# Top-k attention: norms and choosing on GpSimd, head sums one step later, film product two steps back

## The diff under test

The two chained norms of a tile (x normalized, then normalized again) become two operations on GpSimd with two reciprocal deviations from one `pow` (`norm`, `rstd`). The gain and offset of the second norm are folded into the film weights in the preparation. GpSimd also negates the maxima and chooses the exponentials, in two operations at the end of its step. VectorE sums by head one step later, after the first round of the next tile. ScalarE keeps U by a copy. The film product of a tile is taken two steps later, behind the turn and the keys of the step, and its bias while the probabilities are awaited. The list of GpSimd is now unrolled over all 32 steps.

```diff
+    def rstd(e, t, s):
+
+        two, rs = k.veps[:, 0, 2 * s:2 * s + 2], k.rstd[:, 0, 2 * s:2 * s + 2]
+        e.wait_ge(ln_mv_done.sem, ln_mv_done.at(t + 1))
+        nc.gpsimd.tensor_tensor(two, k.mv[:, 0, s, 1:2].to_broadcast([P, 2]), k.eps2[:], ALU.add).then_inc(ln_ve_done.sem, 1)
+        e.wait_ge(ln_ve_done.sem, ln_ve_done.at(t + 1))
+        nc.gpsimd.tensor_tensor(rs, two, k.half[:, 0:2], ALU.pow).then_inc(ln_rstd_done.sem, 1)
+
+    def norm(e, t, s):
+
+        e.wait_ge(ln_rstd_done.sem, ln_rstd_done.at(t + 1))
+        if not (isinstance(t, int) and t < 2):
+            e.wait_ge(xt_full.sem, xt_full.at(t - 1))
+            e.wait_ge(u_kept.sem, u_kept.at(t - 1))
+        e.nop(nofuse=True)
+        nc.gpsimd.tensor_scalar(k.xn[:, s, 0, :], k.x[:, t, :], k.mv[:, 0, s, 0:1], k.rstd[:, 0, 2 * s:2 * s + 1],
+                                ALU.subtract, ALU.mult).then_inc(ln_out_done.sem, 1)
+        nc.gpsimd.tensor_scalar(XS[:, t, :], k.x[:, t, :], k.mv[:, 0, s, 0:1], k.rstd[:, 0, 2 * s + 1:2 * s + 2],
+                                ALU.subtract, ALU.mult).then_inc(b_out.sem, 1)
...
-    def keep_u(e, t, s):
...
+    def negate_max(e, t, s):
+        e.wait_ge(tk.sem, tk.at(16 * t + 2))
         e.nop(nofuse=True)
-        nc.gpsimd.tensor_copy(U[:, t, :], k.xn[:, s, 0, :]).then_inc(u_kept.sem, 1)
-
-    def rstd_u(e, t, s):
-
-        r, v = k.rstd[:, 0, s:s + 1], k.veps[:, 1, s:s + 1]
-        e.wait_ge(ln_rstd_done.sem, ln_rstd_done.at(t + 1))
-        nc.gpsimd.tensor_tensor(v, k.mv[:, 0, s, 1:2], r, ALU.mult).then_inc(b_step.sem, 1)
-        e.wait_ge(b_step.sem, b_step.at(3 * t + 1))
-        nc.gpsimd.tensor_tensor(v, v, r, ALU.mult).then_inc(b_step.sem, 1)
-        e.wait_ge(b_step.sem, b_step.at(3 * t + 2))
-        nc.gpsimd.tensor_tensor(v, v, k.eps[:, 0:1], ALU.add).then_inc(b_step.sem, 1)
-        e.wait_ge(b_step.sem, b_step.at(3 * t + 3))
-        nc.gpsimd.tensor_tensor(k.rstd[:, 1, s:s + 1], v, k.half[:, 0:1], ALU.pow).then_inc(b_rstd.sem, 1)
-
-    def norm_in(e, t):
-
-        e.wait_ge(b_out.sem, b_out.at(t + 1))
+        nc.gpsimd.tensor_scalar(nm[:, s, :], m8[:, 0, :, 0], -SCALE, None, ALU.mult).then_inc(nm_done.sem, 1)
+
+    def choose(e, t, s):
+
+        e.wait_ge(tk.sem, tk.at(16 * t + 16))
+        nc.gpsimd.tensor_scalar(flat(W2[:, s, :, :]), flat(W2[:, s, :, :]), TAKEN, None, ALU.is_equal).then_inc(c_step.sem, 1)
+        e.wait_ge(e_done.sem, e_done.at(t + 1))
+        e.wait_ge(c_step.sem, c_step.at(t + 1))
         e.nop(nofuse=True)
-        nc.gpsimd.tensor_tensor(XS[:, t, :], XS[:, t, :], rows[:, 0, :], ALU.mult).then_inc(l2_step.sem, 1)
-        e.wait_ge(l2_step.sem, l2_step.at(2 * t + 1))
-        e.nop(nofuse=True)
-        nc.gpsimd.tensor_tensor(XS[:, t, :], XS[:, t, :], rows[:, 1, :], ALU.add).then_inc(l2_step.sem, 1)
-
-    l2_step = sem("l2_step", 2 * TILES)
+        nc.gpsimd.tensor_tensor(flat(EX[:, s, :, :]), flat(W2[:, s, :, :]), flat(EX[:, s, :, :]), ALU.mult).then_inc(sel_done.sem, 1)
...
     def pool_step(e, t, s):
 
         o = 1 - s
+        negate_max(e, t, s)
         if more(t, 1):
             mask_scores(e, t + 1, o)
-        if more(t, 2):
-            keep_u(e, t + 2, s)
-        if more(t, 2):
-            norm_in(e, t + 2)
+        if more(t, 3):
+            norm(e, t + 3, o)
         if more(t, 2):
             e.wait_ge(v_full.sem, v_full.at(t + 1))
             e.nop(nofuse=True)
             ctx_copy(t + 2, s)
-        if more(t, 4):
-            rstd(e, ln_sems, t + 4, s, 0)
-            e.wait_ge(b_out.sem, b_out.at(t + 3))
-            rstd_u(e, t + 4, s)
-        if not (isinstance(t, int) and t == 0):
-            modulate(e, t - 1, o)
         if isinstance(t, int) and t < route.PAIRS:
             route.pool_pair(e, t)
+        if not (isinstance(t, int) and t < 2):
+            modulate(e, t - 2, s)
+        if more(t, 4):
+            rstd(e, t + 4, s)
+        choose(e, t, s)
...
+        for t in range(4):
+            rstd(e, t, t % 2)
+            if t < 3:
+                norm(e, t, t % 2)
         mask_scores(e, 0, 0)
-        late_tiles(e, lambda t, s: pool_step(e, t, s))
+        for t in range(TILES):
+            pool_step(e, t, t % 2)
+        modulate(e, TILES - 2, 0)
         modulate(e, TILES - 1, 1)
...
+        shift = EX.rearrange("p a h j -> p (a h j)")[:, 0:2 * D].rearrange("p (a d) -> p a d", a=2)
+        gain, beta = rows[:, 0, :], rows[:, 1, :]
+        V.tensor_tensor(shift[:, 0, :], wf[:, 0:D], beta, ALU.mult)
+        V.tensor_tensor(shift[0:1, 1, :], bf[0:1, 0:D], beta[0:1, :], ALU.mult).then_inc(prep.sem, 1)
+        e.wait_ge(prep.sem, prep.at(7))
+        once = (1.0 + EPS) ** -0.5
+        V.tensor_tensor(wf[:, D:2 * D], wf[:, D:2 * D], shift[:, 0, :], ALU.add)
+        V.tensor_tensor(bf[0:1, D:2 * D], bf[0:1, D:2 * D], shift[0:1, 1, :], ALU.add)
+        V.scalar_tensor_tensor(wf[:, 0:D], wf[:, 0:D], once, gain, ALU.mult, ALU.mult)
+        V.scalar_tensor_tensor(bf[0:1, 0:D], bf[0:1, 0:D], once, gain[0:1, :], ALU.mult, ALU.mult).then_inc(prep.sem, 1)
...
-        if r == 0:
-            V.tensor_scalar(nm[:, s, :], m8[:, 0, :, 0], -SCALE, None, ALU.mult).then_inc(nm_done.sem, 1)
...
         e.nop(nofuse=True)
         topk_round(e, t, s, 0)
+        if not (isinstance(t, int) and t == 0):
+            head_sums(e, t - 1, o)
         if isinstance(t, int) and 2 <= t < 16:
             e.wait_ge(before.sem, min(route.AHEAD + 2 * t - 2, TILES))
             e.nop(nofuse=True)
         if more(t, 4):
             stats_a(e, t + 4, s)
         topk_round(e, t, s, 1)
-        if more(t, 3):
-            e.wait_ge(u_kept.sem, u_kept.at(t + 2))
-            e.nop(nofuse=True)
-            e.wait_ge(xt_full.sem, xt_full.at(t + 2))
-            e.wait_ge(b_out.sem, b_out.at(t + 2))
-            norm_a(e, t + 3, o)
         topk_round(e, t, s, 2)
         if more(t, 4):
+            e.wait_ge(b_out.sem, b_out.at(t + 3))
             aggregate_a(e, t + 4, s)
         topk_round(e, t, s, 3)
-        e.wait_ge(e_done.sem, e_done.at(t + 1))
-        e.wait_ge(tk.sem, tk.at(16 * t + 16))
-
-        V.scalar_tensor_tensor(flat(EX[:, s, :, :]), flat(W2[:, s, :, :]), TAKEN, flat(EX[:, s, :, :]), ALU.is_equal, ALU.mult).then_inc(sel_done.sem, 1)
+
+    def head_sums(e, t, s):
+        V = nc.vector
         e.wait_ge(sel_done.sem, sel_done.at(t + 1))
+        e.nop(nofuse=True)
         V.tensor_reduce(sums[:, s, :], EX[:, s, :, :], AX.X, ALU.add).then_inc(n_step.sem, 1)
         e.wait_ge(n_step.sem, n_step.at(2 * t + 1))
         V.reciprocal(rec[:, s, :], sums[:, s, :]).then_inc(n_step.sem, 1)
...
         late_tiles(e, lambda t, s: dve_step(e, t, s))
+        head_sums(e, TILES - 1, 1)
         k.perturb(e)
...
     def act_step(e, t, s):
 
         o = 1 - s
-        film = not (isinstance(t, int) and t == 0)
+        chosen = not (isinstance(t, int) and t == 0)
+        if more(t, 2):
+            e.wait_ge(xt_full.sem, xt_full.at(t + 3))
+            nc.scalar.copy(k.xnT[:, s, 0:P], ps[:, 0, 0:P]).then_inc(xt_laid.sem, 1)
+            act_keys(e, t + 2, s)
+        if not (isinstance(t, int) and t < 2):
+            act_film(e, t - 2, s)
         if more(t, 1):
             act_scores(e, t + 1, o)
         e.wait_ge(v_full.sem, v_full.at(t + 1))
         nc.scalar.copy(vs[0:CTX, s, :, :].rearrange("p b d -> p (b d)"), ps[0:CTX, 4, 0:2 * D]).then_inc(v_laid.sem, 1)
-        if film:
+        if chosen:
             act_scale(e, t - 1, o)
         if more(t, 2):
-            e.wait_ge(xt_full.sem, xt_full.at(t + 3))
-            nc.scalar.copy(k.xnT[:, s, 0:P], ps[:, 0, 0:P]).then_inc(xt_laid.sem, 1)
-            act_keys(e, t + 2, s)
-        if film:
-            e.wait_ge(a_full.sem, a_full.at(t))
-            nc.scalar.copy(aT[0:CTX, o, :], ps[0:CTX, 5, 0:P]).then_inc(a_laid.sem, 1)
+            act_query(e, t + 2, s)
         e.wait_ge(nm_done.sem, nm_done.at(t + 1))
         for h in range(H):
             last = nc.scalar.activation(EX[:, s, h, :], W[:, s, h, :], ACT.Exp, bias=nm[:, s, h:h + 1], scale=SCALE)
         last.then_inc(e_done.sem, 1)
-        if film:
-            e.wait_ge(c_full.sem, c_full.at(t))
-            nc.scalar.copy(cT[:, o, :], ps[:, 6, 0:P]).then_inc(cT_laid.sem, 1)
-        if more(t, 2):
-            act_query(e, t + 2, s)
+        if chosen:
+            act_turned(e, t - 1, o)
         if more(t, 3):
-            act_norm_u(e, t + 3, o)
-        if film:
-            act_film(e, t - 1, o)
+            act_keep_u(e, t + 3, o)
+        if chosen:
+            act_context(e, t - 1, o)
...
     def pe_step(e, t, s):
 
         o = 1 - s
-        film = not (isinstance(t, int) and t == 0)
+        chosen = not (isinstance(t, int) and t == 0)
+        if more(t, 2):
+            pe_turn(e, t + 2, s)
+            pe_keys(e, t + 2, s)
+        if not (isinstance(t, int) and t < 2):
+            pe_film(e, t - 2, s)
         if more(t, 1):
             pe_scores(e, t + 1, o)
```

(108 more changed lines are left out.)

## The program it belongs to

```python
def _L1_xattn_ref(x_text, x_vision, text_mask, vision_mask, ...):
    B, T, DT, G, DV = (16, 64, 128, 72, 96)   # the inputs: 64 batches of 64 tokens, 64 context rows
    H, DH = (4, 32)
    K_TOP = 32
    Q = (x_text @ Wq).reshape(Bb, Tt, H, DH)
    K = (x_vision @ Wk).reshape(Bb, Gg, H, DH)
    scores = jnp.einsum('bthd,bghd->bhtg', Q, K) / np.sqrt(DH)
    scores = jnp.where(vision_mask[:, None, None, :], scores, -jnp.inf)
    topv, topi = jax.lax.top_k(scores, K_TOP)
    probs = jax.nn.softmax(topv, axis=-1)
    attn = jnp.zeros_like(scores).at[bi, hi, ti, topi].set(probs)
    attn_mean = attn.mean(axis=1)
    c_t = jnp.einsum('btg,bgd->btd', attn_mean, x_vision @ Wv) * text_mask[..., None]
    x = layernorm(x_text, g_norm_in, b_norm_in)
    scale_in, shift_in = jnp.split(c_t @ W_film_in + b_film_in, 2, axis=-1)
    x = x * (1.0 + mod_gate * scale_in) + mod_gate * shift_in
    y = s4d(x, ...)          # then film_out, a residual, a norm and a feed-forward part
    ...
# called as _L1_xattn_ref(_layernorm(x, axis=-1), ctx_768, ...)
```

## Where the time went without the edit

| what | value |
|---|---|
| median time of 3 runs | 1470.05 us |
| span of the profiled execution | 1472.1 us |
| TensorE matmul, busy in the span | 1315.6 us (89%) |
| VectorE, busy in the span | 1092.2 us (74%) |
| ScalarE, busy in the span | 906.6 us (62%) |
| GpSimd, busy in the span | 708.8 us (48%) |
| first and last sum by head (line 1762) | 483.7 and 719.3 us |

### Its profile

The page is one execution under the profiler, slowest core; times in us unless marked ns, Lnnn a source line. Parts: engine busy times, 40 slices in busy tenths (PEclk is TensorE's granted clock), DMA queues, the critical chain, the costliest instruction groups (busy, mean ns, idle before and its releaser), DMA issues.

```text
span 1472.1 us, 49263 instructions
## 1 busy us (share of the span) xinstructions
PE 1315.6 (89%) x17517; PEld 1012.5 (69%) x17517; DVE 1092.2 (74%) x4511; ACT 906.6 (62%) x1997; POOL 708.8 (48%) x1359
## 2 busy tenths in 40 slices
PE   6999999999757777788878799989999999999997
PEld 5788888888646444444546667667777777788885
DVE  6878878887432999999989743348889998866664
ACT  5666666565424776777413355455788888855553
POOL 3655555576444888776457421114434333333330
PEclk9999999999867998999989899999999999999999
DMA  8050000000444000800030010000000000000000
GB/s 193 3 129 0 0 0 1 3 28 14 123 136 119 15 15 17 187 1 1 2 69 1 1 38 0 0 1 2 3 2 0 0 3 3 2 10 7 7 15 23
DMA packets 67152, 43.15 MB, mean 29 GB/s; under 512 B 24746, under 2 KB 63492, under 8 KB 66884
## 3 DMA queue, kind: packets, MB, share of 16 engines
q1 hardware_dynamic: 58628, 33.97, 9.4%
q0 software_dynamic: 2048, 4.20, 1.0%
q10 hardware_dynamic: 6336, 3.15, 0.7%
HBM read 28.71 MB, written 12.58 MB: 28 GB/s over the span
## 4 chain that ended last, share of the span: by engine, by line
PE 60%; DVE 20%; ACT 8%; issue 7%; POOL 2%; DMA 1%; another core or an unknown queue 1%; DVEq 0%; SPq 0%; ACTq 0%; POOLq 0%
DVE arena L1711 5%; PE ps L2698 4%; PE ps L2350 4%; PE ps L337 4%; PE ps L344 4%; DVE arena L1705 4%; PE ps L386 4%; PE ps L2341 4%; PE ps L2705 4%; PE ps L366 4%; PE ps L2779 3%; PE ps L377 3%; PE ps L357 2%; PE ps L2759 2%; PE ps L2692 2%
## 5 line engine op out<-in xcount | busy, mean ns | idle before, releaser
L3211 POOL TENSOR_TENSOR arena<-arena 128x512 f32<-128x512 f32 x64 | 67.9, 1060 | 109.3 <-DVE arena L3133 109.3
L1711 DVE MATCH_REPLACE8 arena<-arena 128x64 f32<-128x64 f32 x512 | 101.7, 208 | 0.5 <-issue 0.2
L2203 DVE TENSOR_SCALAR_CACHE_REDUCE thr_hits<-thr_abs,thr_candidate 128x512 bf16<-128x512 f32 (+1 forms) x248 | 101.7, 476 | 0.0
L2350 PEld LDWEIGHTS ps<-arena,toeplitz 128*128 128x128 f32 x512 | 63.4, 192 | 21.8 <-issue 12.2
L1705 DVE MAX8 arena<-arena 128x8 f32<-128x64 f32 x512 | 75.8, 210 | 2.9 <-issue 2.0
L2423 ACT ACTIVATE toeplitz<-ps,arena 128x512 f32<-128x512 f32 x64 | 42.3, 685 | 57.8 <-PE ps L2341 57.7
L616 POOL TENSOR_TENSOR arena<-arena 128x1024 f32<-128x1024 f32 x32 | 61.4, 1919 | 33.8 <-DVE arena L557 33.8
L538 DVE TENSOR_REDUCE arena<-ps 128x16 f32<-128x1024 f32 x32 | 39.1, 1223 | 51.3 <-PE ps L357 51.3
L2698 PE MATMUL ps<-arena,toeplitz 96*128 96x128 f32 x512 | 70.5, 281 | 7.4 <-ACT arena L2932 5.1
L3185 POOL TENSOR_TENSOR ln_veps<-ln_mv,eps 128x1 f32<-128x1 f32 x64 | 12.3, 192 | 128.6 <-DVE ln_mv L2971 128.5
L386 PEld LDWEIGHTS ps<-arena 128*64 128x64 f32 x1024 | 60.3, 139 | 19.7 <-issue 11.3
(11 more groups left out here) (472 smaller groups left out, 4223.6 us busy)
## 6 DMA issues: line engine op xcount, KB each, us to landing
toeplitz<-ssm_toeplitz_scratch SPq DMA_DIRECT2D x2, 2048.0 KB, 18.1
arena<-L_ffn_packed SPq DMA_DIRECT2D x24, 128.5 KB, 3.1
toeplitz<-L_ffn_packed SPq DMA_DIRECT2D x24, 128.5 KB, 2.1
f_rows<-arena SPq DMA_DIRECT2D x2, 1536.0 KB, 9.5
f_outs<-arena ACTq DMA_DIRECT2D x12, 256.0 KB, 2.3
ssm_toeplitz_scratch<-ssm_padded_kernel SPq DMA_DIRECT2D x1, 2048.0 KB, 11.3
out<-x_res SPq DMA_DIRECT2D x8, 256.0 KB, 2.3
arena<-ctx SPq DMA_DIRECT2D x2, 768.0 KB, 5.9
```

Source lines behind the costliest of these rows:

```text
L1711: ins = V.match_replace(W2[:, s, h, :], m8[:, r, h, :], src[:, s, h, :], TAKEN)
L2203: ins = V.tensor_scalar(self.hits[:, j, at:at + n], self.abs[:, at:at + n], self.cand[:, c:c + 1].bitcast(F32), 0.0, ALU.is_ge, ALU.add, a ...
L2350: last = nc.tensor.matmul(ps[:, 3 + x % 2, j * P:(j + 1) * P], hT[:, u % 3, j * P:(j + 1) * P], w2[:, x, c, :], start=(c == 0 and j == 0), ...
L3211: G_.tensor_tensor(probs, probs, rc[:, s, :].unsqueeze(2).to_broadcast([P, heads, CTX]), ALU.mult).then_inc(s_prob.sem, 1)
```

## A guess before measuring

VectorE was taken to bound the 32 top-k steps. Gains of 7 us over 16 late steps and 4 us over 14 with gathers, 11 less 2 us, made about 9 to 10 us: 1460 us, range 1449 to 1473.

## Timing with the edit

The kernel now needs 0.72% more time.

The changed kernel takes 1474.01 us, the median of 9 runs (1472.33 to 1482.81). Beside it the kernel before took 1464.69 us (9 runs, 1461.30 to 1471.19). The ratio is 1.0072, with a 95% interval of 1.0054 to 1.0090: slower by 0.7%.

A forecast was written before the change was run, and what follows sets the result against it.

The forecast's parts named there:

- VectorE sets the pace: In the third sublayer's 32 top-k steps VectorE bounds: busy 19.42 of 20 us late, 36.98 of 40 us with gathers.
- Nearly even: GpSimd's load per step: two 128x128 operations, a copy and narrow operations leave; two norms, a comparison and a 0.73 us product come.
- The loop across the engines: Choice, head sums, scaling, exponentials, next scores and mask: 13 us over two steps, 6.5 us per step, so late steps keep 0.45 us.
- The two charges of 1 us: Set against the gain: 1 us for the last head sums waiting for GpSimd, 1 us for extra preparation.
- The strongest way to slower: Comparison and norms 1 us dearer per GpSimd step: 14 gather steps 0.8 us longer, late ones near 6.9 us, 1481 us.

## Afterwards

### Why the prediction was wrong

The forecast was 1460 us, faster by 10 us than the time known then; measured were 1474.01 us, slower by 0.7% than the kernel before, which took 1464.69 us beside it. The main cause is the choosing of the exponentials on GpSimd: it filled GpSimd's list further in the very steps that this list already paced. With the choice alone put back on VectorE the kernel took 1444.3 us, 0.9865 of the time before, so the rest of the change is a gain.

**"VectorE sets the pace" held in the late steps only.** In the 13 steps that also start the experts' gathers (the prediction counted 14), GpSimd's list set it, as soon as GpSimd's first lead was used up: in the kernel before, the list ran 8.38 us from mask to mask with no pause over 0.31 us, and from tile 6 to tile 12 the sums by head came every 8.4 us. The prediction read busy shares, 36.98 of 40 us for VectorE and 34.16 for GpSimd, and called that little room. It was none: the pauses of 0.2 and 0.3 us ahead of the gathers, and gaps of about 0.1 us between dependent operations on GpSimd, count as idle, though GpSimd waited there for no other engine. A look at the list of GpSimd in order of time would have shown it.

**"Nearly even" for GpSimd was the step that failed.** The prediction set what GpSimd gains against what it loses, with the new norms and the comparison priced by the copy, 0.29 us for 128x128, and gave a step with gathers a gain of 0.3 us. Those three operations took 0.81, 0.78 and 0.88 us, 1.6 us more than three copies. The kernel before was profiled twice; in the second profile, what left is 2.56 us of such a step (a copy, two 128x128 operations, a chain of four narrow ones). In the changed kernel, what came is 3.57 us: norms 1.54 us, choice 1.83 us with its hand-over, negation 0.20 us. From start to start the mask became 0.21 us shorter, and the rest of the list 0.14 us longer. So the step grew by 0.94 us, from 8.38 to 9.32 us. Over the ten intervals from tile 2 to tile 12 that would be 9.4 us; it was 12.4 us, as the first of them had been 7.5 to 7.9 us long while GpSimd's lead lasted. When the comparison and the product were done on GpSimd on a spare buffer that nobody waits for, with the choice itself on VectorE, steps with gathers went from 7.5 back to 9.2 us and the kernel from 0.9865 to 1.0007 of the time before. So the load alone is 1.4%, about 21 us. TensorE's clock is not behind these steps: its granted clock from 520 to 560 us was 0.87 before (second profile), 0.82 after the change and 1.00 with the choice back on VectorE, but in that stretch GpSimd waited for another engine 0.6 us at most in each of the three.

The Trainium skill, GPSIMD Engine Reference, section Engine selection, says that elementwise work with two inputs is about twice as slow on GpSimd as on VectorE, and that with one input it is roughly at line rate. For two inputs of 128x512 the trace of the changed kernel has 1.06 to 1.31 us on GpSimd and 0.69 us on VectorE, which is 1.5 to 1.9 times. The trace does not agree for one input with scalars: on GpSimd the one-input comparison of 128x256 took 0.87 us, more than the two-input product of the same shape (0.73 us), and a one-input norm of 128x128 took 0.80 us, against 0.33 us on VectorE. Here the measurement decides.

**The loop across the engines was real, but its size came out by luck.** The prediction put 6.5 us per late step to a loop of choice, head sums, scaling, scores and mask, and a gain of 0.45 us from a step of 6.9 us. That 6.9 us does not follow from its own row (12 choosings in 79 us are 6.6 us each), and both profiles of the kernel before have 7.39 us from tile 15 to tile 27. Late steps went from 7.39 to 6.89 us, a gain of 0.50 us: both levels were nearly 0.5 us too low, and the difference came out. The loop's price shows beside the kernel that has the choice on VectorE and the same two operations on GpSimd with nobody waiting for them: 6.56 us. Over all 31 intervals that kernel took 234.6 us and the changed one 244.1 us, so the dependence, less what VectorE saves by it, is 0.65%, about 10 us. It isn't the wait of VectorE as such: with the head sums moved one more round back, steps with gathers stayed at 9.38 us. What the loop does with gathers showed when the norms alone went back to VectorE (1468.63 us, 1.0017 of the time before): steps alternated, 7.6 us where GpSimd worked through, 8.8 to 9.8 us where the mask waited for scores that a late choice, two steps back, had delayed through head sums, scaling and TensorE.

**The two charges of 1 us.** For the end, where the last head sums wait for GpSimd, 1 us was too little: in the changed kernel VectorE waited 1.91 us for the last choice (the sum at 718.65 us). Yet the last interval was as long as before, 6.40 and 6.42 us, since the sum before it now stands behind a round of the last tile. From the last head sum to VectorE's copies of the convolution it was 28.05 us before and 28.01 us after. The charge for the preparation can't be told from the profiles: the first round of the first tile began at 464.28 us in the second profile of the kernel before and at 464.99 us after the change, but at 477.28 us in the first profile of the kernel before.

**The account**, from the second profile of the kernel before to that of the changed one: the first sum comes 3.9 us later, partly because it now stands in the next tile's step; tiles 0 to 2 take 4.1 us more, tiles 2 to 12 take 12.4 us more, tiles 12 to 31 take 8.3 us less. That makes 12.1 us, of which 10.4 us are left in the spans (1461.2 and 1471.6 us).

**The strongest way to slower was the right one.** The prediction named it: 1 us more per step on GpSimd, GpSimd pacing the steps with gathers, 1481 us. It gave all slower outcomes together a chance of 0.15, which was too small. It had the late steps stay near 6.9 us there and gain nothing; 6.89 us is what they took, but against 7.39 us before, so they kept their gain.

What stays open: which link of the loop (ScalarE's order, GpSimd's, or TensorE's clock) would be the cheapest to loosen; that wasn't tried.

### What to carry to other kernels

Before work moves to an engine with a lower busy share, read that engine's list in order of time in each stage: if the stretch between two marks of a step has no pause but the fixed gaps, it is full, whatever its share. Price an operation by a row of the same operation on the same engine; a copy's time is no price for a comparison or a norm with scalars. Where a moved operation stands between two others on its old engine, count both its load on the new engine and the loop that its result now goes through: here 1.4% and 0.65%. The same norms on GpSimd were worth about 0.65% while GpSimd was free of the choice, and cost 0.55% while it wasn't, so parts of a change are not to be judged alone.

### What the runs showed of the hardware

GpSimd's operations with one tensor and scalars were dear. One comparison of 128x256 took 0.87 us, where a product of two such tensors took 0.73 us; a subtraction and product with two scalars per partition took 0.80 us for 128x128, where a sum of two tensors of that shape took 0.45 to 0.46 us and a copy 0.29 us. On VectorE the same norm took 0.33 to 0.37 us, and comparison and product in one operation 0.43 us.

The norm on VectorE was slower beside some of GpSimd's work. In the kernel with the norms alone back on VectorE, the second norm of a tile took 0.33 to 0.35 us in most steps, also while GpSimd issued a gather. In the three steps where it began during GpSimd's masking of 128x256 it took 0.76 to 0.82 us, and 0.48 to 0.50 us where it began during a two-input operation of 128x128. Each time it ended 0.1 us behind GpSimd's operation.
